# Softmax maxima as biases of sixteen exponentials per sample, in three of four attentions

### What is the reference?

```python
# 0: scaled products times a key mask, later keys zeroed (they still count in the softmax)
dots = einsum('bhqd,bhkd->bhqk', q, k) / sqrt(HD) * x2_mask * causal
# 1: one key and value head for all query heads, later keys at -inf
scores = where(causal, -inf, einsum('bnhd,bmd->bhnm', q, k) * scale)
# 3: a mask that is given as an input, with biases in q, k and v
scores = where(attn_mask == 0, -inf, einsum('nhsd,nhtd->nhst', q, k) / sqrt(D))
# each
attn = softmax(scores); y = (attn @ v) @ Wo.T + bo
x = x + tanh(g_xattn[i]) * y
```

### Which lines change?

DVE no longer subtracts the maxima: it multiplies them by minus the scale, and ACT takes the exponential with that product as the per-row bias. As the bias holds for one head, each half is eight instructions of 128 columns. In stages 0 and 2 they read the scores from PSUM. The first half's eight now stand first in ACT's step, ahead of the copies of xcT and headT; the second half's stay behind these. In stage 6 PE's two bf16 products per half, which wrote the given mask, are gone; DVE adds the mask as it moves the scores to SBUF, takes the maximum there, and ACT works in place.

```diff
@@ -567,7 +567,6 @@
 
         def attention_pe(pe, a):
             st = 2 * a
-            additive = given_q if a == 3 else causal_q
 
             def N(m):
                 return NB * a + m
@@ -621,12 +620,14 @@
                     wait(pe, S["x_added"], NB * st)
                 wait(pe, S["pT_ready"], 2 * M(b) - 1 + pair)
                 for g in (2 * pair, 2 * pair + 1):
-                    pe.matmul(ps[:, g, :], ident_b[:, :], bc(additive[:, :], 4, 1), start=True, stop=True)
+                    if a < 3:
+                        pe.matmul(ps[:, g, :], ident_b[:, :], bc(causal_q[:, :], 4, 1), start=True, stop=True)
                 for j in range(4):
                     for g in (2 * pair, 2 * pair + 1):
                         rows = slice(32 * g, 32 * g + 32)
                         last = pe.matmul(ps[:, g, j * P:(j + 1) * P], qm[rows, s, j % 2, j // 2, :],
-                                         kT[rows, s, j // 2 % KEY_TILES[a], :], start=False, stop=True, skip_group_check=True)
+                                         kT[rows, s, j // 2 % KEY_TILES[a], :], start=(a == 3 and j == 0), stop=True,
+                                         skip_group_check=True)
                 last.then_inc(S["s_done"], 1)
 
             def turn_probs(b, half):
@@ -717,11 +718,17 @@
 
             def exponentiate(b, half):
                 act.wait_ge(S["less_ready"], 2 * M(b) + half + 1)
-                cols = exps[:, half * 8 * P:(half + 1) * 8 * P]
-                act.activation(cols, cols, ACT.Exp, scale=SCALE).then_inc(S["ex_ready"], 1)
+                wait(act, S["t_done"], 2 * M(b))
+                for i in range(8 * half, 8 * half + 8):
+                    cols = exps[:, i * P:(i + 1) * P]
+                    ins = act.activation(cols, cols if a == 3 else ps[:, i // 4, i % 4 * P:(i % 4 + 1) * P], ACT.Exp,
+                                         bias=nm[:, b % 2, i:i + 1], scale=SCALE)
+                ins.then_inc(S["ex_ready"], 1)
 
             def step(b, s):
                 o = 1 - s
+                if exists(b):
+                    exponentiate(b, 0)
                 if exists(b + 1):
                     act.wait_ge(S["xT_done"], NB * st + b + 2)
                     wait(act, S["v_done"], N(b))
@@ -737,12 +744,11 @@
                     wait(act, S["h_turned"], N(b) - 1)
                     act.copy(headT[:, :], ps[:, 7, :]).then_inc(S["hT_ready"], 1)
                 if exists(b):
-                    exponentiate(b, 0)
                     exponentiate(b, 1)
                     if a == 0:
                         wait(act, S["on_ready"], b - 1)
                         act.activation(e0[:, s, :].rearrange("q (t g p) -> q g t p", t=2, g=4),
-                                       nm[:, s, :].rearrange("q (g t p) -> q g t p", t=2, g=4), ACT.Exp, scale=-SCALE)\
+                                       nm[:, s, :].rearrange("q (g t p) -> q g t p", t=2, g=4), ACT.Exp)\
                            .then_inc(S["e0_ready"], 1)
                 if exists(b + 1):
                     act.wait_ge(S["qk_done"], N(b) + 2)
@@ -795,13 +801,17 @@
                         scores = ps[:, 2 * half:2 * half + 2, :].rearrange("p g (j n) -> p (g j) n", n=P)
                         most = nm[:, s, 8 * half:8 * half + 8]
                         dve.wait_ge(S["s_done"], n)
+                        if a == 3:
+                            masked = exps[:, half * 8 * P:(half + 1) * 8 * P].rearrange("p (i n) -> p i n", n=P)
+                            dve.tensor_tensor(masked, scores, bc(am_f[:, :], 8, 1), ALU.add).then_inc(S["masked"], 1)
+                            dve.wait_ge(S["masked"], 2 * b + half + 1)
+                            scores = masked
                         dve.tensor_reduce(most, scores, AX.X, ALU.max).then_inc(S["max_done"], 1)
                         dve.wait_ge(S["max_done"], n)
                         if a == 0:
-                            dve.tensor_scalar(most, most, floor[:, :], None, ALU.max).then_inc(S["nm_ready"], 1)
-                            dve.wait_ge(S["nm_ready"], 2 * b + half + 1)
-                        dve.tensor_tensor(exps[:, half * 8 * P:(half + 1) * 8 * P].rearrange("p (i n) -> p i n", n=P),
-                                          scores, bc(most, P, 2), ALU.subtract).then_inc(S["less_ready"], 1)
+                            dve.tensor_scalar(most, most, floor[:, :], -SCALE, ALU.max, ALU.mult).then_inc(S["less_ready"], 1)
+                        else:
+                            dve.tensor_scalar(most, most, -SCALE, None, ALU.mult).then_inc(S["less_ready"], 1)
                 if exists(b - 1):
                     normalise(b - 1, o)
                 if exists(b + 1):
```

More of the change, by code:

```diff
@@ L232, in flamingo_program @@
             bn_done mv_ready veps_ready rstd_ready xn_ready bias_added x_added
-            xT_done xT_ready qk_done v_done q_ready k_ready v_ready s_done max_done nm_ready hi_ready nm_hl_ready
+            xT_done xT_ready qk_done v_done q_ready k_ready v_ready s_done masked max_done nm_ready hi_ready nm_hl_ready
             less_ready ex_ready t_done pT_ready hT_ready h_turned p_ready e0_ready o_done rec_ready mix_ready on_ready oT_done oT_ready
```

### Where does the old version spend its time?

One profiled execution on the slowest core, in us unless ns is written; L12 is line 12 of the kernel. 1 busy time (PEld: TensorE's weight loads), 2 busy tenths in 40 slices (PEclk: granted clock), 3 DMA queues, 4 the chain that ended last, 5 costly groups with the idle time before them and its releaser, 6 DMA issues.

```text
span 799.0 us, 16051 instructions; the slowest of 8 cores (782.2 to 799.0 us)
## 1 busy us (share of the span) xinstructions
PE 651.6 (82%) x6466; PEld 462.7 (58%) x6474; DVE 420.5 (53%) x981; ACT 275.8 (35%) x517; POOL 200.4 (25%) x307
## 2 busy tenths in 40 slices
PE   2999986999996899889999866799985895665665
PEld 2787763577774476777877544677763542222223
DVE  2579876558786410566777568456674141111112
ACT  1254451235552313354545211346652231111110
POOL 2001112311773302243334123011002432111111
PEclk9699997569998799999999979899997698557677
DMA  8940000000011000000000059000001999999981
GB/s 254 328 163 1 2 1 0 1 1 2 1 37 71 1 0 1 1 2 2 3 2 3 3 177 328 23 2 1 2 2 62 283 319 352 348 346 344 349 304 58
DMA packets 11608, 83.47 MB, mean 104 GB/s; under 512 B 3328, under 2 KB 4608, under 8 KB 6784
## 3 DMA queue, kind: packets, MB, share of 16 engines
q1 hardware_dynamic: 7952, 80.88, 30.2%
q0 software_dynamic: 2560, 1.06, 0.5%
q10 hardware_dynamic: 1024, 0.53, 0.2%
HBM read 79.82 MB, written 1.05 MB: 101 GB/s over the span
## 4 chain that ended last, share of the span: by engine, by line
PE 48%; DMA 17%; issue 15%; DVE 10%; ACT 7%; POOL 3%; SPq 1%; another core or an unknown queue 0%; DVEq 0%; POOLq 0%; ACTq 0%
DMA weights_early<-in_experts 9%; DMA expert_slot<-in_experts 6%; PE ps L628 4%; PE ps L592 4%; PE ps L1498 4%; PE ps L932 4%; PE ps L1509 3%; PE ps L636 3%; PE ps L960 2%; PE ps L624 2%; ACT wide L1053 2%; PE ps L878 2%; PE ps L1730 2%; PE ps L1711 2%; PE ps L646 2%
## 5 line engine op out<-in xcount | busy, mean ns | idle before, releaser
L288 POOL TENSOR_TENSOR veps<-mv,const 128x1 f32<-128x1 f32 x64 | 15.1, 236 | 326.0 <-DVE mv L283 325.1
L798 DVE TENSOR_REDUCE nm<-ps 128x8 f32<-128x1024 f32 x48 | 58.5, 1220 | 30.1 <-PE ps L628 29.7
L1812 DVE COPY o_part<-ps 128x256 f32<-128x256 f32 x32 | 13.6, 424 | 115.4 <-PE ps L1730 115.4
L628 PEld LDWEIGHTS ps<-kT,qm 32*128 32x128 f32 x768 | 50.1, 199 | 21.8 <-issue 21.8
L1679 POOL DMA_DIRECT2D o_all<-o_part x64 | 32.1, 506 | 122.2 <-DVE o_part L1812 122.2
L628 PE MATMUL ps<-kT,qm 32*128 32x128 f32 x768 | 59.8, 297 | 0.0
L803 DVE TENSOR_TENSOR probs<-ps,nm 128x1024 f32<-128x1024 f32 x48 | 58.8, 1224 | 1.7
L636 PE MATMUL ps<-const,probs 128*128 128x128 f32 x384 | 52.8, 284 | 3.8 <-ACT probs L721 3.7
L721 ACT ACTIVATE probs<-probs 128x1024 f32<-128x1024 f32 x48 | 49.6, 1057 | 15.2 <-DVE probs L803 15.2
L636 PEld LDWEIGHTS ps<-const,probs 128*128 128x128 f32 x384 | 45.9, 147 | 7.7 <-ACT probs L721 6.1
L772 ACT COPY probs<-ps 128x1024 f32<-128x1024 f32 x48 | 47.5, 1029 | 6.3 <-PE ps L636 5.8
(11 more groups left out here) (253 smaller groups left out, 1412.1 us busy)
## 6 DMA issues: line engine op xcount, KB each, us to landing
weights_early<-in_experts SPq DMA_DIRECT2D x12, 2048.0 KB, 28.1
expert_slot<-in_experts SPq DMA_DIRECT2D x8, 2048.0 KB, 40.4
wide<-in_experts SPq DMA_DIRECT2D x3, 2048.0 KB, 33.7
weights_mid<-in_experts SPq DMA_DIRECT2D x3, 2048.0 KB, 36.8
after_slot<-in_experts SPq DMA_DIRECT2D x3, 2048.0 KB, 40.6
groups_slot<-in_experts SPq DMA_DIRECT2D x3, 2048.0 KB, 44.3
weights_early<-in_weights SPq DMA_DIRECT2D x1, 2377.5 KB, 28.4
weights_early<-in_weights SPq DMA_DIRECT2D x1, 2180.0 KB, 20.4
```

The costliest lines, as they stand in the source:

```text
L628: last = pe.matmul(ps[:, g, j * P:(j + 1) * P], qm[rows, s, j % 2, j // 2, :], kT[rows, s, j // 2 % KEY_TILES[a], :], start=False, stop=Tr ...
L798: dve.tensor_reduce(most, scores, AX.X, ALU.max).then_inc(S["max_done"], 1)
```

### What were the times without the change?

| | |
|---|---|
| median of 3 runs | 803.03 us (798.01 to 805.24) |
| profiled execution | 800.78 us, span of its slowest core (2) 799.0 us |
| busy in that span | PE 82%, DVE 53%, ACT 35%, POOL 25% |
| stage 0, 22 to 126 us | PE 94.30, DVE 79.93, ACT 44.79 us of 104 |
| stage 2, 156 to 232 us | PE 72.59, DVE 53.90, ACT 35.74 us of 76 |
| stage 6, 512 to 614 us | PE 89.57, DVE 66.13, ACT 51.88 us of 102 |
| a sample's first maximum to the addition that ends the step | stage 0: 73.08 to 82.41, stage 2: 188.93 to 196.95, stage 6: 546.52 to 555.66 |
| a sample's first maximum to that of the next sample | stage 0: 73.08 to 85.86, stage 2: 220.79 to 231.01, stage 6: 546.52 to 557.71 |

### Did it help?

Run time went up by 5.7%.

The changed kernel takes 847.33 us (844.43 to 854.88) against 802.75 us, a ratio of 1.0574 with the interval 1.0502 to 1.0645: 5.7% slower. That lies in the range of the forecast, near its upper end, and in its direction.

What follows compares the result with a forecast made beforehand. Steps of stages 0, 2 and 6 were taken as a loop through three engines, closed by PE's in-order list. Together 4.5 us for each of eight samples, 36, less some 6, gave about 30 over 803: 832 us, between 816 and 849.

Steps and rivals of the forecast that it cites:

- Two instructions with biases start 0.25 us apart, so a half takes 2.1 us: Stages 0, 2 and 6, ACT: eight exponentials replace one of 1.06 us a half, adding 2 us a sample.
- The order costs more than the sum: ACT's step: xcT's copy, behind maximum, product and eight exponentials, starts some 3.6 us after stage 2's first maximum, delaying PE's list.
- 1.8 us a sample in stage 2, with the product at 0.25 us: Stage 2: the late copy plus about 5.8 us of PE work moves the step's end from 8.0 to about 9.8 us.
- 11.2 becomes 12.8 us a step in stage 6: Stage 6: PE saves 1.2 us of mask products, but xcT's copy waits 4.9 us; 1.6 us more a sample.
- In stage 0 half is given back, 1.1 us a sample: Stage 0: DVE's 5.4 us of maxima and subtractions had held back normalisation, so the period goes from 9.3 to 10.4 us.
- The stated way to a gain: Exponentials at 1.2 us a half bring the copy 0.9 us earlier, for some 790 us; faster by over 1%: 0.05.

### Why was the prediction right, and where its sum was off?

**The main cause.** The change makes PE wait for ACT. Each half (eight of a sample's sixteen heads) is now eight exponentials of 128 columns in place of one of 1024, 2.2 to 2.45 us instead of 1.06, and the first half's stand ahead of the copy of xcT, the turned input from which PE makes the queries. With one exponential a half, and the rest of the change left in, the kernel took 810.2 us: 37 of the 45 us lost come back. Two other parts stand on the same path, and removing either gives much of it back too: the mask's addition on DVE in stage 6 (832.2 us with the mask on PE) and DVE's small product in stage 2 (830.3 us without it; 814.6 us without both). These shares overlap, since each part lengthens the same wait of PE; they are not to be added to the 37.

**"Two instructions with biases start 0.25 us apart, so a half takes 2.1 us": right.** Eight took 2.17 to 2.27 us reading PSUM and 2.45 reading SBUF. The starts are 0.25 us apart (0.249, the median on core 5) from PSUM and 0.29 (0.292) from SBUF. The Trainium skill, ScalarE: Activation LUTs, section What ACT_TABLE_LOAD costs, says that an activation with a per-partition bias takes about 280 ns and 0.833 ns a column, and that neighbours overlap by about 93 ns. An estimate by that page is 387 ns for one and 294 ns from start to start; the trace agrees from SBUF, and is a little shorter from PSUM.

**"The order costs more than the sum": wrong as a reason.** The prediction put the loss on xcT's copy standing behind the exponentials. It does stand there, and PE waits 2.1 us for it in each step of stage 6. But with the first half's exponentials put back behind the copies the kernel took 852.6 us, no better: PE then waits for the turns and the next scores instead. And with the order left in but one exponential a half, stage 6 took 104.9 us, no more than before (105.1). The length does it, and the order only says where PE waits.

**"1.8 us a sample in stage 2, with the product at 0.25 us": too small, and for the wrong reason.** 14 us were forecast for the eight samples and 21.5 measured. One term that was mis-sized is the product: 0.17 us elsewhere, but 3.4 to 4.0 us five times on each core while GpSimd works on 2048 columns. Without the product the stage took 116.9 us instead of 134.1, so the rest of the change costs it about 4 us against the median of before (11 against its three fastest cores), not 14. The other is PE's list behind the copy. The copy came where it was forecast, 3.5 us after the first maximum (3.6 forecast), but from the queries to the addition that ends the step 4.9 us passed and not 5.8 and more, so that a step with a short product ended 8.8 us after its first maximum and not 9.8 (8.0 to 8.2 before). Nor was the 0.3 us from the first maximum to the copy of before typical: two of the six steps inside the stage had 0.3 and 0.4 us, the other four 1.8 to 2.5, as here (core 5):

```profile
228.58 1.21 DVE L798 TENSOR_REDUCE nm<-ps 128x8 f32<-128x1024 f32 x1
...
230.51 0.37 ACT L733 COPY xcT<-ps 128x256 f32<-128x256 f32 x1 [3.48 <-PE ps L586]
```

The product's wait could have been read ahead of time, since DVE's normalisation of x, also an operation from SBUF to SBUF, lasted 1.35 and 1.90 us instead of 0.40 beside GpSimd in the trace of before, while the subtraction from PSUM to SBUF kept its 1.22 us there (core 2):

```profile
215.59 4.58 POOL L490 TENSOR_TENSOR weights_early<-weights_early,expert_slot 128x2048 f32<-128x2048 f32 x1
...
218.97 1.35 DVE L298 TENSOR_SCALAR xn<-x_all,mv,rstd 128x256 f32<-128x256 f32 x1
...
221.74 4.57 POOL L484 TENSOR_TENSOR wide<-wide,weights_early 128x2048 f32<-128x2048 f32 x1
222.03 1.22 DVE L803 TENSOR_TENSOR probs<-ps,nm 128x1024 f32<-128x1024 f32 x1
```

The Trainium skill, SBUF — State Buffer, section Who interferes with whom, says that a DVE instruction in a mode that uses two ports, which a tensor_scalar can enter, and a GpSimd instruction exclude each other for the whole instruction, and that on trn2 a reduction never contends. The trace agrees: the product ended 0.03 us after GpSimd's instruction did, and the maxima from PSUM kept 1.2 us beside it. No run measured the product with its input in PSUM, so that it is the port and not something else that the two share is argued, not shown; that the overlap with GpSimd does it is shown by the times of the ends.

**"11.2 becomes 12.8 us a step in stage 6": direction and mechanism right, too small.** A step took 13.7 us. The copy came where it was forecast, 5.05 us after the addition of the mask began (4.9 forecast), and PE stood idle for it. The forecast counted this wait and not what follows it: behind 2.1 us of idle PE the granted clock was at the lower of its two levels, 1.2 instead of 2.4 GHz, for part of the step (0.86 of the upper level over the stretch, 1.00 before). The values' products took 1.92 us instead of 1.03. With the gap filled by idle products the clock stayed at 1.00, and the same work from the queries to the step's end took 5.2 us instead of 7.0, though a step was only 0.4 us shorter, because the filler was too long (840.3 us for that kernel, a gain within its uncertainty). The Trainium skill, TensorE: Matmul & The Clock Gate, section Part 1, says that the slow clock is the default and activity releases it, with two levels and none between; the trace agrees as far as the two lengths of the same products and the granted clock of 1.00 and 0.50 in two stretches of one step go.

**"In stage 0 half is given back, 1.1 us a sample": right.** 8.8 us were forecast for the eight samples and 6.1 measured. With one exponential a half the stage is 4.7 us faster than before (119.4 against 124.1), so the length of the exponentials costs it 10.8 us and the rest of the change gives 4.7 of them back.

**The sum.** About 30 us were forecast, 45 measured. The product's waits (17 us) and the clock in stage 6 (1.8 us a step) were missed, and stage 2's delay without the product was put too high (14 us against about 4). The errors partly cancelled, and that the time still lay in the range is in part luck. The stated way to a gain, exponentials at 1.2 us a half, was tried in effect: with 1.15 us a half the kernel still took 810.2 us and not 790. The product's waits in stage 2 remained, where three steps took 14.8 to 16.0 us instead of 9.7 to 10.4, about 16 us together.

### What carries over to other kernels?

Splitting one instruction into eight to save work on another engine costs eight fixed parts, so first ask which engine is waited for: here PE's next input came from ACT, behind the eight. Before a small SBUF-to-SBUF product goes on DVE's part of the chain, look for long GpSimd instructions in the same stretch, since it may last as long as they do; a maximum that is negated as it is taken from PSUM did not. A gap of some 2 us on PE costs more than its length where the clock falls behind it, as it did here (1.8 us more), so compare lengths of the same product on both sides of the gap.

### What did the runs show of the hardware that was not expected?

- A DVE product of 128x8 took 0.17 us alone and up to 3.98 us beside a GpSimd addition or subtraction of 128x2048 (4.5 us), ending within 0.03 us of it in all forty cases on the eight cores.
- Behind 2.1 us of idle PE in each step of stage 6 the granted clock was at 1.2 GHz for part of the step (0.86 to 0.90 over the stretch); with one gap of 0.81 us in each step it stayed at 1.00, with three gaps of 0.7 to 1.0 us at 0.97 to 1.00.
- An exponential of 128x128 with a bias started every 0.249 us from PSUM and every 0.292 us from SBUF (medians), while a single one of 128x1024 with a bias took 1.12 us from PSUM and 1.15 us from SBUF.
